# Two matrix-multiply additions of sample 0 given to VectorE, and every order made anew

**Profiler page.** The page is one execution under the profiler, slowest core; times in us unless marked ns, Lnnn a source line. Parts: engine busy times, 40 slices in busy tenths (PEclk is TensorE's granted clock), DMA queues, the critical chain, the costliest instruction groups (busy, mean ns, idle before and its releaser), DMA issues.

```text
span 141.7 us, 2975 instructions; the slowest of 8 cores (139.6 to 141.7 us)
## 1 busy us (share of the span) xinstructions
PE 123.1 (87%) x716; PEld 70.5 (50%) x716; DVE 110.9 (78%) x199; ACT 100.3 (71%) x162; POOL 69.4 (49%) x104
## 2 busy tenths in 40 slices
PE   5997669599879898998999999999999998776680
PEld 2354335365555655555655664646656564343330
DVE  0427998899899449987998479999988977889750
ACT  3014758749996599599998798998587577847900
POOL 1000143394086089919575964974987366750000
PEclk9999999956985699999999999999999999999868
DMA  4999999401001200122600440111235702119526
GB/s 107 223 303 311 311 332 320 159 0 44 0 13 38 44 0 0 33 52 77 222 0 11 175 130 11 33 24 22 49 110 179 266 16 44 33 34 376 228 103 231
DMA packets 10480, 16.53 MB, mean 117 GB/s; under 512 B 7520, under 2 KB 8416, under 8 KB 10464
## 3 DMA queue, kind: packets, MB, share of 16 engines
q1 hardware_dynamic: 10464, 16.35, 36.4%
HBM read 7.29 MB, written 6.55 MB: 98 GB/s over the span
## 4 chain that ended last, share of the span: by engine, by line
PE 53%; DVE 17%; issue 10%; DMA 7%; ACT 7%; SPq 1%; POOL 1%; DVEq 1%; ACTq 0%; POOLq 0%
PE unit_a L435 9%; PE unit_a L593 9%; DMA x<-in_x 7%; PE unit_c L435 7%; PE head_ps L533 4%; DVE g L977 4%; PE unit_b L553 3%; PE head_ps L435 3%; PE unit_b L578 3%; DVE bn L864 3%; PE unit_c L553 2%; PE unit_a L578 2%; PE unit_c L578 2%; DVE l L906 2%; PE unit_b L435 2%
## 5 line engine op out<-in xcount | busy, mean ns | idle before, releaser
L840 POOL TENSOR_TENSOR w<-w,r 128x800 f32<-128x800 f32 x14 | 28.9, 2061 | 11.6 <-ACT r L721 11.6
L834 POOL TENSOR_TENSOR cum<-g,cum 128x400 f32<-128x400 f32 x16 | 16.5, 1033 | 23.2 <-DVE cum L891 23.1
L864 DVE BATCH_NORM_STATS2 bn<-x 128x6 f32<-128x400 f32 x32 | 16.0, 560 | 5.0 <-DMA x<-in_x 5.0
L593 PE MATMUL unit_a<-w,wp_neg 128*128 128x400 f32 x44 | 17.0, 510 | 0.0
L906 DVE SCALAR_TENSOR_TENSOR l<-l,g 128x800 f32<-128x800 f32 (+1 forms) x12 | 15.5, 1296 | 1.8 <-ACT l L676 1.8
L672 ACT ACTIVATE l<-cum,ln_floor 128x800 f32<-128x800 f32 (+1 forms) x12 | 14.2, 1186 | 1.7 <-POOL cum L834 1.7
L435 PE MATMUL unit_a<-x,diag 128*128 128x400 f32 x36 | 14.0, 512 | 0.6 <-ACT r L721 0.4
L435 PE MATMUL unit_c<-x,wa_scaled 128*128 128x400 f32 x32 | 13.8, 558 | 0.0
L676 ACT ACTIVATE l<-l 128x800 f32<-128x800 f32 (+1 forms) x12 | 13.1, 1092 | 0.4
L435 PE MATMUL head_ps<-zeros 128*128 128x512 bf16 x34 | 11.1, 477 | 1.6 <-DVE zeros L1015 1.6
L822 POOL TENSOR_TENSOR parts_u<-parts_u 128x102 f32<-128x102 f32 x8 | 5.4, 673 | 10.5 <-DVE parts_u L951 10.5
(11 more groups left out here) (122 smaller groups left out, 263.4 us busy)
## 6 DMA issues: line engine op xcount, KB each, us to landing
x<-in_x SPq DMA_DIRECT2D x7, 800.0 KB, 15.2
out<-w SPq DMA_DIRECT2D x7, 800.0 KB, 3.8
stack_e<-parts_e SPq DMA_DIRECT2D x32, 38.2 KB, 1.9
stack_u<-parts_u SPq DMA_DIRECT2D x32, 38.2 KB, 2.0
late<-in_late_in SPq DMA_DIRECT2D x1, 520.0 KB, 16.0
x<-in_x SPq DMA_DIRECT2D x1, 400.0 KB, 3.7
x<-in_x SPq DMA_DIRECT2D x2, 200.0 KB, 4.6
out<-w SPq DMA_DIRECT2D x1, 400.0 KB, 3.4
```

The source lines that it names most:

```text
L593: last = nc.tensor.matmul(bank("o", n, h, e), wp_neg[:, :], one_run(wt[n], h, e), start=False, stop=True, skip_group_check=True)
L834: pool.tensor_tensor(one_run(cum[n], h, 0), one_run(gt[n], h, 0), odd_before(cum[n], h), ALU.add).then_inc(even_pool, 1)
L840: pool.tensor_tensor(half(wt[n], h), half(wt[n], h), half(rt[n], h), ALU.mult).then_inc(y_pool, 1)
L864: last = dve.bn_stats(bn[:, n, q, :], xt[n][:, q * PAIRS:(q + 1) * PAIRS])
```

**Starting point.**

- time, median of 3 executions: 145.52 us (143.55 to 145.56)
- the profiled execution: 143.28 us
- its span on the slowest core (core 7): 141.7 us
- spans of the 8 cores: 139.6 to 141.7 us
- TensorE products busy: 123.1 us (87%)
- VectorE busy: 110.9 us (78%)
- ScalarE busy: 100.3 us (71%)
- GpSimd busy: 69.4 us (49%)

**Computes.**

```python
def _L0_conv_ref(x, Wa, ba, Wp, bp, temp, denom_bias):
    w = jnp.einsum('nctv,oc->notv', x, Wa) + ba[None, :, None, None]
    w = w.reshape(N, H, hd, T, V).transpose(0, 1, 3, 4, 2).reshape(N, H, T * V, hd)
    w_sq = w * w
    denom = jnp.maximum(jnp.cumsum(w_sq, axis=2), 1e-12)
    w_normed = w_sq / denom + denom_bias
    tmp = jnp.sum(w_normed, axis=-1) * temp
    Pi = jax.nn.softmax(tmp, axis=2)
    dots = jnp.cumsum(w_sq * Pi[..., None], axis=2) / (jnp.cumsum(Pi, axis=2) + 1e-08)[..., None]
    attn = 1.0 / (1.0 + dots)
    y = -(w * Pi[..., None]) * attn
    ...
    y = jnp.einsum('nctv,oc->notv', y, Wp) + bp[None, :, None, None]
    return jax.nn.relu(y + res)

x = x + _L0_conv_ref(_gn(x), ...)   # _gn: group norm, 32 groups; x is 64 x 128 x 64 x 25, float32
```

**Change tried.** GE_ON_DVE gets the two halves of sample 0, so that two steps `gacc` leave TensorE and two steps `gaccd` join VectorE. UNITS and the ORDER of all engines are new; the steps in them are otherwise the same, but for the filling products of zeros. Of these there were 48 (34 in `fillh`, 12 in `fills`, 2 in `behindw`), and there are 50 (28 in `fillh`, 12 in `fills`, 4 in `behindw`, 6 in `fillv`). The parts below are those about sample 0 and its neighbours.

```diff
-GE_ON_DVE = [(7, 0), (7, 1)]
+GE_ON_DVE = [(0, 0), (0, 1), (7, 0), (7, 1)]
...
 UNITS = {
     "a": """
-        w.0.0 w.1.1 w.2.1 s.0.0 o.0.0 o.0.1 w.5.0 s.2.0 o.1.1 o.2.0 o.2.1 w.7.1 o.3.0 o.3.1 o.4.0 o.4.1 s.6.0
-        o.6.0 o.6.1 o.7.1
+        w.0.0 w.1.1 w.2.1 s.0.0 o.0.0 w.4.1 s.1.1 w.5.1 w.6.0 w.6.1 w.7.0 s.3.1 s.4.1 s.5.1 s.6.1 s.7.1
     """,
     "b": """
-        w.1.0 w.2.0 w.3.0 s.0.1 s.1.0 o.1.0 s.2.1 s.3.0 s.4.0 s.5.0 o.5.0 s.6.1 s.7.1
+        w.0.1 w.3.0 s.0.1 s.1.0 o.1.0 s.2.1 s.3.0 s.4.0 s.5.0 s.6.0 o.6.0 o.6.1 o.7.1
     """,
     "c": """
-        w.0.1 w.3.1 w.4.0 w.4.1 s.1.1 w.5.1 w.6.0 w.6.1 w.7.0 s.3.1 s.4.1 s.5.1 o.5.1 s.7.0 o.7.0
+        w.1.0 w.2.0 w.3.1 w.4.0 o.0.1 w.5.0 s.2.0 o.1.1 o.2.0 o.2.1 w.7.1 o.3.0 o.3.1 o.4.0 o.4.1 o.5.0 o.5.1
+        s.7.0 o.7.0
     """,
...
 "PE"
-        fillh.18 mean.0 fillh.2 var.0 fillh.6 bias.0 wide.0.0 mean.1 wide.0.1 var.1 fillh.2 wide.1.0 bias.1
-        wide.1.1 fillh.2 mean.2 fillh.4 var.2 heads.0 rowmax.0 behindw.2.0.1 bias.2 wide.2.0 sums.0 wide.2.1
-        fills.2.3 wide.3.0 wide.3.1 mean.3 erow.0.0 var.3 heads.1 erow.0.1 rowmax.1 gacc.0.0 wide.4.0 sums.1
-        urow.0.0 gacc.0.1 bias.3 resp.0.0 urow.0.1 proj.0.0 erow.1.0 fills.2.4 heads.2 resp.0.1 rowmax.2
+        fillh.18 mean.0 var.0 fillh.6 wide.0.0 bias.0 fillh.2 mean.1 wide.0.1 var.1 wide.1.0 bias.1 fillh.2
+        mean.2 wide.1.1 var.2 heads.0 rowmax.0 behindw.2.0.1 bias.2 wide.2.0 sums.0 wide.2.1 wide.3.0 wide.3.1
+        fills.4.3 mean.3 erow.0.0 var.3 heads.1 behindw.2.3.0 erow.0.1 rowmax.1 wide.4.0 sums.1 urow.0.0
+        fillv.6.4 bias.3 resp.0.0 urow.0.1 proj.0.0 erow.1.0 heads.2 resp.0.1 rowmax.2 proj.0.1 sums.2
...
 "DVE"
-        ae.0.0 max.1 hot.1 scan.0.0 maxh.1 ebias.1 cum.3.0 ae.0.1 ao.0.1 scan.0.1 cum.3.1 d.1 mr.3 lnu.1
-        ratio.2 final.0.0 ae.1.0 max.2 ao.1.0 hot.2 cum.4.0 maxh.2 ebias.2 scan.1.0 final.0.1 d.2 ratio.3
+        ao.0.0 max.1 hot.1 scan.0.0 maxh.1 gaccd.0.0 ebias.1 cum.3.0 cum.3.1 mr.3 ae.0.1 ao.0.1 d.1 scan.0.1
+        gaccd.0.1 ratio.2 lnu.1 final.0.0 ao.1.0 ae.1.0 max.2 hot.2 cum.4.0 maxh.2 ebias.2 scan.1.0 final.0.1
```

More of the change, by code:

```diff
@@ L69 @@
     "PE": """
-        fillh.18 mean.0 fillh.2 var.0 fillh.6 bias.0 wide.0.0 mean.1 wide.0.1 var.1 fillh.2 wide.1.0 bias.1
-        wide.1.1 fillh.2 mean.2 fillh.4 var.2 heads.0 rowmax.0 behindw.2.0.1 bias.2 wide.2.0 sums.0 wide.2.1
-        fills.2.3 wide.3.0 wide.3.1 mean.3 erow.0.0 var.3 heads.1 erow.0.1 rowmax.1 gacc.0.0 wide.4.0 sums.1
-        urow.0.0 gacc.0.1 bias.3 resp.0.0 urow.0.1 proj.0.0 erow.1.0 fills.2.4 heads.2 resp.0.1 rowmax.2
-        proj.0.1 sums.2 wide.4.1 gacc.1.0 wide.5.0 heads.3 urow.1.0 erow.1.1 rowmax.3 erow.2.0 resp.1.0
@@ L75 @@
[L75 to L79, removed]
@@ L80 @@
-        gacc.5.1 heads.7 erow.6.0 urow.5.1 rowmax.7 proj.5.0 gacc.6.0 sums.7 erow.6.1 urow.6.0 proj.5.1
-        gacc.6.1 erow.7.0 urow.6.1 proj.6.0 fills.2.4 erow.7.1 urow.7.0 fills.2.4 proj.6.1 urow.7.1 proj.7.0
-        projq.7.1.1 projq.7.1.0
+        fillh.18 mean.0 var.0 fillh.6 wide.0.0 bias.0 fillh.2 mean.1 wide.0.1 var.1 wide.1.0 bias.1 fillh.2
+        mean.2 wide.1.1 var.2 heads.0 rowmax.0 behindw.2.0.1 bias.2 wide.2.0 sums.0 wide.2.1 wide.3.0 wide.3.1
+        fills.4.3 mean.3 erow.0.0 var.3 heads.1 behindw.2.3.0 erow.0.1 rowmax.1 wide.4.0 sums.1 urow.0.0
@@ new lines @@
+        fillv.6.4 bias.3 resp.0.0 urow.0.1 proj.0.0 erow.1.0 heads.2 resp.0.1 rowmax.2 proj.0.1 sums.2
+        wide.4.1 gacc.1.0 wide.5.0 heads.3 urow.1.0 erow.1.1 rowmax.3 fills.2.4 erow.2.0 resp.1.0 gacc.1.1
+        sums.3 proj.1.0 gacc.2.0 urow.1.1 erow.2.1 urow.2.0 wide.5.1 resp.1.1 heads.4 proj.1.1 gacc.2.1
+        wide.6.0 rowmax.4 resp.2.0 urow.2.1 proj.2.0 wide.6.1 erow.3.0 sums.4 resp.2.1 wide.7.0 proj.2.1
+        gacc.3.0 heads.5 erow.3.1 urow.3.0 wide.7.1 erow.4.0 rowmax.5 fills.2.4 gacc.3.1 resp.3.0 sums.5
@@ L83 @@
+        urow.3.1 proj.3.0 gacc.4.0 erow.4.1 heads.6 resp.3.1 urow.4.0 proj.3.1 rowmax.6 erow.5.0 gacc.4.1
+        resp.4.0 urow.4.1 proj.4.0 sums.6 erow.5.1 gacc.5.0 resp.4.1 urow.5.0 proj.4.1 gacc.5.1 heads.7
+        erow.6.0 urow.5.1 rowmax.7 proj.5.0 gacc.6.0 sums.7 erow.6.1 urow.6.0 proj.5.1 gacc.6.1 erow.7.0
+        urow.6.1 proj.6.0 fills.2.4 erow.7.1 urow.7.0 fills.2.4 proj.6.1 urow.7.1 proj.7.0 projq.7.1.1
+        projq.7.1.0
     """,
@@ L85 @@
         devsq.0 rstd.0 scalewa.0 biasw.0 sq.0.0 devsq.1 cw.0.0 sq.0.1 rstd.1 scalewa.1 lnc.0.0 expc.0.0
[L86 to L94, removed]
@@ L95 @@
-        lne.6.0 chs.7 expg.6.0 lnd.7 res.6.0 lno.6.1 lne.6.1 expg.6.1 lno.7.0 lne.7.0 res.6.1 expg.7.0 lno.7.1
-        lne.7.1 res.7.0 expq.7.1.1 expq.7.1.0 res.7.1
+        biasw.1 lnc.0.1 expc.0.1 devsq.2 sq.1.0 sq.1.1 cw.0.1 rstd.2 cw.1.0 exph.0 biasw.2 cw.1.1 sq.2.0 chs.0
+        lnc.1 cw.2.0 expc.1 cw.2.1 sq.2.1 lnd.0 devsq.3 sq.3.0 cw.3.0 rstd.3 cw.3.1 sq.3.1 lno.0.0 lne.0.0
+        exph.1 lnc.2 chs.1 expg.0.0 expc.2 lno.0.1 lne.0.1 biasw.3 lnd.1 sq.4.0 expg.0.1 cw.4.0 lnc.3 expc.3
+        exph.2 chs.2 lno.1.0 lnd.2 sq.4.1 cw.4.1 lne.1.0 sq.5.0 cw.5.0 expg.1.0 lnc.4 exph.3 lno.1.1 expc.4
@@ new lines @@
+        lne.1.1 chs.3 lno.2.0 lne.2.0 expg.1.1 expg.2.0 lnd.3 lnc.5.0 cw.5.1 sq.5.1 lno.2.1 expc.5.0 lne.2.1
+        lnc.5.1 sq.6.0 cw.6.0 exph.4 expg.2.1 expc.5.1 sq.6.1 cw.6.1 chs.4 lnc.6.0 lno.3.0 lnd.4 cw.7.0 sq.7.0
+        lne.3.0 expc.6.0 lnc.6.1 expg.3.0 sq.7.1 cw.7.1 exph.5 lne.3.1 lno.3.1 expc.6.1 chs.5 expg.3.1 lnd.5
+        lne.4.0 lno.4.0 lnc.7.0 expg.4.0 expc.7.0 lno.4.1 lne.4.1 lnc.7.1 exph.6 expg.4.1 lno.5.0 chs.6
+        lne.5.0 expc.7.1 lnd.6 expg.5.0 lno.5.1 lne.5.1 res.5.0 expg.5.1 exph.7 lno.6.0 lne.6.0 res.5.1 chs.7
@@ L97 @@
+        expg.6.0 lnd.7 res.6.0 lno.6.1 lne.6.1 expg.6.1 lne.7.0 lno.7.0 res.6.1 expg.7.0 lno.7.1 lne.7.1
+        res.7.0 expq.7.1.1 expq.7.1.0 res.7.1
     """,
     "DVE": """
-        stats.0 mr.0 stats.1 stats.2 cum.0.0 stats.3 cum.0.1 mr.1 stats.4 ratio.0.0 ratio.0.1 cum.1.0 max.0
-        hot.0 cum.1.1 maxh.0 mr.2 ebias.0 stats.5 stats.6 cum.2.0 stats.7 d.0 ratio.1 lnu.0 cum.2.1 ao.0.0
-        ae.0.0 max.1 hot.1 scan.0.0 maxh.1 ebias.1 cum.3.0 ae.0.1 ao.0.1 scan.0.1 cum.3.1 d.1 mr.3 lnu.1
@@ L102 @@
-        ratio.2 final.0.0 ae.1.0 max.2 ao.1.0 hot.2 cum.4.0 maxh.2 ebias.2 scan.1.0 final.0.1 d.2 ratio.3
[L103 to L111, removed]
+        stats.0 stats.1 mr.0 stats.2 cum.0.0 stats.3 cum.0.1 mr.1 stats.4 ratio.0.0 ratio.0.1 cum.1.0 max.0
@@ new lines @@
+        hot.0 cum.1.1 maxh.0 mr.2 ebias.0 stats.5 stats.6 d.0 cum.2.0 stats.7 ratio.1 lnu.0 cum.2.1 ae.0.0
+        ao.0.0 max.1 hot.1 scan.0.0 maxh.1 gaccd.0.0 ebias.1 cum.3.0 cum.3.1 mr.3 ae.0.1 ao.0.1 d.1 scan.0.1
+        gaccd.0.1 ratio.2 lnu.1 final.0.0 ao.1.0 ae.1.0 max.2 hot.2 cum.4.0 maxh.2 ebias.2 scan.1.0 final.0.1
+        d.2 ratio.3 lnu.2 cum.4.1 max.3 hot.3 ao.1.1 maxh.3 ae.1.1 ebias.3 scan.1.1 ao.2.0 ae.2.0 scan.2.0
+        cum.5.0 final.1.0 d.3 ratio.4 ae.2.1 lnu.3 ao.2.1 scan.2.1 max.4 cum.5.1 final.1.1 hot.4 maxh.4
@@ new lines @@
+        ebias.4 ratio.5.0 cum.6.0 final.2.0 ae.3.0 ao.3.0 scan.3.0 d.4 cum.6.1 ratio.5.1 lnu.4 final.2.1
+        cum.7.0 ao.3.1 max.5 ae.3.1 hot.5 scan.3.1 ae.4.0 maxh.5 ebias.5 ratio.6.0 ao.4.0 scan.4.0 d.5
+        ratio.6.1 lnu.5 final.3.0 ae.4.1 max.6 hot.6 cum.7.1 ao.4.1 scan.4.1 final.3.1 ae.5.0 maxh.6 ebias.6
+        ao.5.0 ratio.7.0 scan.5.0 final.4.0 ae.5.1 ao.5.1 d.6 scan.5.1 lnu.6 ratio.7.1 final.4.1 max.7 hot.7
+        ae.6.0 ao.6.0 maxh.7 ebias.7 scan.6.0 final.5.0 ae.6.1 ao.6.1 d.7 scan.6.1 lnu.7 final.5.1 ae.7.0
@@ L112 @@
+        ao.7.0 scan.7.0 gaccd.7.0 final.6.0 ae.7.1 ao.7.1 scan.7.1 gaccd.7.1 y.7.0 final.6.1 yq.7.1.1 yq.7.1.0
+        final.7.0 finalq.7.1.1 finalq.7.1.0
     """,
     "POOL": """
-        even.0.0 rstd1.0 even.0.1 const.0 scalewa.2 rstd1.1 scalewa.3 even.1.0 even.1.1 diag.0 erest.0 elo.0
-        even.2.0 minus.0 biaso.0 biaso.1 urest.0 ulo.0 even.2.1 scalewa.4 rstd1.2 minus.1 even.3.0 erest.1
-        elo.1 y.0.0 even.3.1 y.0.1 urest.1 ulo.1 even.4.0 erest.2 scalewa.5 elo.2 minus.2 diag.1 urest.2
@@ L117 @@
[L117 to L120, removed]
+        even.0.0 rstd1.0 biaso.0 rstd1.1 even.0.1 const.0 scalewa.2 even.1.0 erest.0 elo.0 even.1.1 minus.0
@@ new lines @@
+        scalewa.3 diag.0 even.2.0 diag.1 biaso.1 urest.0 ulo.0 rstd1.2 even.2.1 scalewa.4 scalewa.5 erest.1
+        even.3.0 elo.1 minus.1 y.0.0 even.3.1 y.0.1 urest.1 ulo.1 even.4.0 erest.2 minus.2 elo.2 urest.2 ulo.2
+        even.4.1 biaso.2 scalewa.6 y.1.0 erest.3 diag.2 elo.3 scalewa.7 minus.3 even.5.0 y.1.1 urest.3 biaso.3
+        ulo.3 diag.3 even.5.1 y.2.0 erest.4 elo.4 even.6.0 y.2.1 minus.4 even.6.1 rstd1.3 urest.4 even.7.0
+        y.3.0 ulo.4 minus.5 erest.5 elo.5 y.3.1 diag.4 even.7.1 urest.5 ulo.5 y.4.0 erest.6 minus.6 elo.6
@@ L121 @@
+        y.4.1 urest.6 ulo.6 y.5.0 minus.7 erest.7 elo.7 y.5.1 y.6.0 urest.7 ulo.7 y.6.1
     """,
@@ L123 @@
```

(7 more changed lines are left out.)

**Predicted.** TensorE was taken to bound the kernel where the change acts. The terms -1.9 - 0.9 + 0.6 + 0.9 gave -1.3 us, so 145.5 - 1.3 = 144.2 us, with a range of 141.5 to 147.0 us.

**After the run.** New time over old: 0.9897, so faster.

| | before | after |
|---|---|---|
| median, 22 executions each | 145.75 us (143.55 to 149.97) | 143.73 us (142.10 to 146.18) |
| ratio to before, 95% interval | | 0.9897 (0.9863 to 0.9930) |
| again, later | 144.61 us (7 executions) | 143.69 us (4), ratio 0.9893 (0.9786 to 1.0000) |
| profiled execution | 143.28 us | 145.02 us |
| its span on the slowest core | 141.7 us | 143.5 us |

The ratios leave out disturbed executions, so they are not the quotient of the two medians. The change made the kernel 1.0% faster, about 1.5 us.

What follows compares the result with a forecast made beforehand.

Steps and rivals of the forecast that it cites:

- the two products that TensorE sheds: TensorE products of 1.67 and 0.86 us, taken off in 40 to 60 us; counted as -1.9 and -0.9 us.
- granted clock of 0.83: TensorE, 40 to 60 us before the change: some products run at the lower of the two levels.
- Without the first product, sample 4's wide product begins 1.9 us sooner.: TensorE: sample 4's wide product, begun at 44.23 us behind that product, can begin near 42.3; counted as -1.9 us.
- VectorE idles for 4.65 us there, and about 0.6 us of the additions is on the path.: VectorE, 40 to 60 us: two additions of 0.58 us; the first precedes sample 1's exponential bias; counted as +0.6 us.
- Three of the eight further zero products cost 0.9 us.: TensorE near this stretch: zero products of 0.30 us each, three not falling into idle time; counted as +0.9 us.
- What is gained before 60 us stays gained.: TensorE from 60 us on: nearly full with the same products, so the 1.3 us gained before is kept.
- The way to the other side: TensorE waits for VectorE's mean step, its clock falls in the full part: 3.4 us cost, 148.9 us; slower by over 2%: 0.10.

**Why the prediction was right, and where its reasons were not.**

The prediction was 144.2 us, 1.3 us less than before; 143.73 us was measured, at a ratio of 0.9897 (0.9863 to 0.9930), which is 1.5 us less. The direction and the size held. The reason given did not: the prediction took the gain to be the two products that TensorE sheds, and moving them alone made the kernel slower. It read the granted clock of 0.83 in this stretch, but gave its rise no term in the sum.

**The main cause.** The change shortens one stretch, from the heads products of sample 1 to those of sample 2 (line 533), from 14.4 us to 12.4 us on the mean of eight cores, and the larger part of that is TensorE's clock. In the kernel before, the granted clock from 40 to 50 us was 0.83 on four cores, where the stretch took 13.7 us, and 0.66 or 0.67 on three, where it took 14.5 to 14.7. In the changed kernel it was 1.00 on all eight, in both of its profiles. Without the 12 products of zeros that it has in this stretch the clock fell on all eight again, and the stretch took 13.9 us. The old orders can reach 12.4 us as well: with four zero products more, and two moved, and nothing else changed, the one core whose clock never fell and on which nothing was held took just that. But it was one of eight. On six others the quicker TensorE brought a GpSimd product beside two short VectorE scans, which then took up to 1.92 us in place of 0.3, and the stretch 16.5 to 17.8 us.

**What the new orders do.** They keep those scans clear of GpSimd's product: none was held on any of 32 cores that ran with them. VectorE's new order alone does not pay, as its three steps moved earlier in the old orders cost time (a ratio of 1.0254, 1.0187 to 1.0321). With these steps, the additions, the zero products and a wait that keeps GpSimd's product off the scans all put into the old orders, the stretch took 14.3 us on the mean, also on the four cores whose clock stayed up. There ScalarE's exponential of sample 2's running sums stood behind a scan of sample 0 that now came later, and began 10.5 to 10.7 us after the heads products of sample 1; in the changed kernel ScalarE takes it first, and it began 6.6 to 7.1 us after them. That ScalarE's place alone is what the old orders lacked was not run; GpSimd's order differs too. The additions are worth the other 0.7 us of the stretch: with them put back on TensorE the changed kernel took 13.1 us there.

**"Without the first product, sample 4's wide product begins 1.9 us sooner."** This was to be the gain on the path. The product did begin sooner, at 42.19 us in place of 44.23, but that is not what ended the stretch. With the two products moved and nothing else, the kernel took 149.06 us beside 145.54, a ratio of 1.0221 (1.0101 to 1.0340), and the stretch took 18.1 us. TensorE only reached its next wait sooner, for a small VectorE step that gives the means of samples 4 to 7.

**"VectorE idles for 4.65 us there, and about 0.6 us of the additions is on the path."** The prediction took VectorE's idle time as room for them. This is the step that failed most. Idle time was counted, not what stands behind each step. With the additions alone the two short scans came to stand beside GpSimd's product of sample 0 on all eight cores, and took up to 1.96 and 1.88 us in place of 0.3. Making GpSimd wait for these scans, and nothing else, took the stretch from 18.1 to 16.2 us. What was left beside that, on core 3, was TensorE's wait of 3.36 us for the step of the means behind them, and the lower clock that came within it. In the changed kernel no short scan was held in 16 traces of cores.

The Trainium skill, in "SBUF — State Buffer", section "Who interferes with whom", says that a VectorE instruction with two SBUF inputs contends with a GpSimd instruction that reads SBUF, and that whoever issues first holds the shared port for its whole instruction while the other blocks. By that rule, the traces agree: the scans read two SBUF rows each, and ended 0.12 and 0.11 us after the GpSimd product beside them. The addition of sample 0's second half reads one input from PSUM, and kept to 0.58 us beside GpSimd's product in the changed kernel. The rule works the other way in the changed kernel, where VectorE's product of line 906 runs from 48.08 to 50.11 us on core 6 and GpSimd's even sum, begun at 48.38, takes 2.61 us in place of 1.03, off the path.

**"Three of the eight further zero products cost 0.9 us."** The sign was wrong. Without the 12 zero products of this place the changed kernel's clock fell on all eight cores within the stretch, and the stretch took 13.9 us in place of 12.4. They stand mostly in waits, and keep the clock at 1.00 from 40 to 50 us, where it was 0.66 on core 7, the slowest, before. What they were worth in the whole time was not settled: without them four executions took 142.83 to 148.66 us.

**"What is gained before 60 us stays gained."** Half right. The products from sample 2 to sample 7 took as long as before (59.8 us and 59.9 to 60.2 us on the mean of the eight cores), so nothing was lost there. But the end grew from 27.0 to 27.8 and 27.5 us in the two profiles. That the sum of the wrong terms, +0.6 for the additions and +0.9 for the zero products against -2.8 for the two products, came close to the measured 1.5 us is luck.

**The way to the other side.** The prediction named, as what would make the change slower, new orders in which TensorE waits for VectorE's step of the means and its clock falls. That is what the additions alone did, though not in the full part after 60 us but ahead of it (from 40.7 to 54.3 us on core 3), and the 149.06 us measured there lie near the 148.9 us that it had named. As about half of that stretch's loss was the held scans, which it had not named, the nearness is luck too.

**What stays open.** The profiles give the stretch 2.0 us less but the mean of the eight cores' spans (the mean core) 0.6 us more in one and 0.2 us less in the other, while over all executions it has 1.1 us less (140.2 for 141.3). The profiled execution of the kernel before was among its fastest. How many of its cores have the held scan in its slower executions was not seen; it was one of eight in the one trace. Nor do the whole times say which part brings the gain: the mean core was 141.6 us with the additions back on TensorE and 141.1 us without the zero products, over four executions each, beside 141.7 us of the kernel before, and one execution differs from the next by up to 2 us in this.

**What to carry to other kernels.**

Before moving a small operation to an engine with idle time, look at what stands behind it in that engine's order and at what the other engines will then reach sooner: here two products less on TensorE, alone, made the kernel 2.2% slower. Read the granted clock of a stretch on every core before pricing steps in it: here it went with most of the difference. Look in the trace for short instructions that take several times their usual time on some cores only, and at what GpSimd runs beside them; whether they meet can hang on the clock of the moment, so that a change which speeds up one engine makes it common. And judge a new order as a whole: six kernels with parts of this one put into the old one, singly or together, showed no gain, and four of them cost 1 to 2.5%.

**What the runs showed of the hardware that was not expected.**

- A VectorE scan of 50 elements with two SBUF inputs took 1.66 to 1.98 us in place of 0.3 beside a GpSimd product of 800 elements, and ended about 0.1 us after it.
- Cores of one program differed in this: of the kernel with four zero products more, six cores had the held scan and two had not, with 16.5 to 17.8 us for the former and 12.4 and 14.4 us for the latter.
- Twelve products of zeros, 0.25 us each at the upper clock (five in 1.24 us), went with a clock of 1.00 on all eight cores and a stretch 1.5 us shorter.
